# Sigmoid attention with the scores laid out by keys, as three f16 products, and the context as the stationary side of the output product

### What does this kernel compute?

```python
Qp = einsum('bqd,ed->bqe', Q, Wq) + bq          # Q is the normalized x; 64 features
Kp = einsum('bkd,ed->bke', K, Wk) + bk          # K and V are ctx_1024
scores = einsum('bqe,bke->bqk', Qp, Kp) / sqrt(128)
scores = where((K_mask == 1)[:, None, :], -inf, scores)
alpha = sigmoid(scores)
x = x + einsum('bqk,bkv->bqv', alpha, V)
```

### Which lines change?

The scores are made with 125 keys on partitions and the 56 queries in columns. The context and the folded queries are each split into two f16 parts, high and low, and the scores are the sum of three f16 products per block of keys (high and high, high and low, low and high), in one PSUM accumulation that begins with the query bias, spread over all keys by a product with a constant matrix. ScalarE casts the high part of the context, VectorE subtracts for the low part, one sample ahead. The sigmoid then leaves the weights in the layout that the output product wants: the twelve transposes, the copy of the output and its turn go. In the output product the context is stationary and the weights move, so that it comes out in the layout of `xT`. The transposed context is refilled after it has been split. In layer 2, TensorE gets 176 waits on the semaphore of the first load of queries ahead of its loop.

```diff
 (scores, TensorE)
-                reach(pe, sig_done, k, 2, j)
-                for m in range(3):
-                    last = nc.tensor.matmul(psum[0:LQ, m, 0:500], qk[j][:], ctxT[j][:, m * 500:(m + 1) * 500],
-                                            start=True, stop=True)
+                reach(pe, sig_done, k, 2, j - 1)
+                for a in range(2):
+                    bank = psum[0:KT, 2 * j + a, 0:HALF_T * LQ].rearrange("p (t q) -> p t q", t=HALF_T)
+                    nc.tensor.matmul(bank, share[:], qbias[j][:].unsqueeze(1).broadcast_to([D, HALF_T, LQ]),
+                                     start=True, stop=False, skip_group_check=True)
+                    for n in range(HALF_T):
+                        t = HALF_T * a + n
+                        for x, (c, q) in enumerate(((0, 0), (0, 1), (1, 0))):
+                            last = nc.tensor.matmul(bank[:, n, :], cT[j][c][:, t * KT:(t + 1) * KT], qk[j][:, q, :],
+                                                    start=False, stop=n == HALF_T - 1 and x == 2, skip_group_check=True)
 (output, TensorE)
-                    last = nc.tensor.matmul(psum[0:LQ, O_BANK, 0:D], alpha[i][:, t, :], cx[i][:, t, :],
+                    last = nc.tensor.matmul(psum[:, O_BANK + i, 0:LQ], cx[i][:, t, :], alpha[i][:, t, :],
                                             start=t == 0, stop=t == NT - 1)
 (step, TensorE)
-                    if not first:
-                        transposes(k, j)
                     scores(k, j)
-                    if not (isinstance(k, int) and k == 0):
-                        turn(k, j)
                     if not first:
                         output(k, j)
 (ahead of the loop, TensorE)
-            for b in range(B):
-                last = nc.tensor.matmul(psum[0:LQ, 0, b:b + 1], qT[:, b * LQ:(b + 1) * LQ], bk[:],
-                                        start=True, stop=True)
+                nc.tensor.matmul(psum[:, c, 0:CH], bk_wide[:], qT[:, c * CH:(c + 1) * CH],
+                                 start=True, stop=True).then_inc(qb_ready, 1)
 (ScalarE)
+            def context(k, j):
+                act.wait_ge(ctxT_in[j], (k + 1) * 16)
+                reach(act, s_ready, k, 2, j - 1)
+                nc.scalar.activation(cT[j][0][:], ctxT[j][:], ACT.Copy).then_inc(c_hi, 1)
...
+                    if not last:
+                        context(*((k, 1) if j == 0 else (k + 1, 0)))
                     reach(act, s_ready, k, 2, j + 1)
-                    nc.scalar.activation(
-                        sig[j][0:LQ, :].rearrange("q (a n) -> q a n", a=3), psum[0:LQ, S_BANKS, 0:500],
-                        ACT.Sigmoid, bias=bias[j][:], scale=SCALE).then_inc(sig_done, 1)
-                    if not first:
-                        leave(k, j)
+                    nc.scalar.activation(sig[j][:].rearrange("p (a t) q -> p a (t q)", a=2),
+                                         psum[0:KT, 2 * j:2 * j + 2, 0:HALF_T * LQ], ACT.Sigmoid,
+                                         scale=SCALE).then_inc(sig_done, 1)
 (VectorE)
+            def context(k, j):
+                reach(dve, c_hi, k, 2, j + 1)
+                reach(dve, s_ready, k, 2, j - 1)
+                nc.vector.tensor_tensor(cT[j][1][:], ctxT[j][:], cT[j][0][:], ALU.subtract).then_inc(c_lo, 1)
...
+                nc.vector.tensor_tensor(alpha[j][:], sig[j][:],
+                                        keep[:, 2 * k + j, :].unsqueeze(2).broadcast_to([KT, NT, LQ]),
+                                        ALU.mult).then_inc(alpha_done, 1)
 (refill of the transposed context, SyncE)
-                        reach(sp, s_ready, k, 2, j + 1)
+                        reach(sp, c_lo, k, 2, j + 1)
                         sp.dma_start(ctxT[j][:], ctxT_d[2 * k + j + 2]).then_inc(ctxT_in[j], 16)
 (key_softmax_attention, TensorE, ahead of the loop; lead=176)
+            for _ in range(lead):
+                pe.wait_ge(qx_in[0], 16)
             over_pairs(pe, step)
```

More of the change, by code:

```diff
@@ L182, in _, with sigmoid_attention @@
                 nc.vector.tensor_scalar(dst[:], dst[:], gamma, beta, ALU.mult, ALU.add).then_inc(done, 1)
-def sigmoid_attention(ph, xT, xnT, ctxT_d, ctx_d, mask_d, wqT_d, bq_d, wk_d, bk_d, ident, psum, ahead=()):
+def sigmoid_attention(ph, xT, xnT, ctxT_d, ctx_d, mask_d, wqT_d, bq_d, wk_d, bk_d, psum, ahead=()):
     SCALE = float(D) ** -0.5
-    DK = 64
+    DK, HALF_T = 64, NT // 2
     nc = ph.nc
@@ L197, in sigmoid_attention @@
         wqT, wk, bq, bk = sb("wqT", [D, DK]), sb("wk", [DK, D]), sb("bq", [DK, 1]), sb("bk", [DK, 1])
+        bk_wide, share = sb("bk_wide", [DK, D]), sb("share", [D, KT], F16)
         masked = sb("masked", [KT, B, NT], I32)
         keep = sb("keep", [KT, B, NT])
-        qT, qkT, qb = sb("qT", [DK, T]), sb("qkT", [D, T]), sb("qb", [LQ, B])
-        qk, bias = [sb(f"qk{i}", [D, LQ]) for i in range(2)], [sb(f"bias{i}", [LQ, 1]) for i in range(2)]
+        qT, qkT, qb = sb("qT", [DK, T]), sb("qkT", [D, 2, T], F16), sb("qb", [D, T], F16)
@@ L202, in sigmoid_attention @@
+        qk, qbias = [sb(f"qk{i}", [D, 2, LQ], F16) for i in range(2)], [sb(f"qbias{i}", [D, LQ], F16) for i in range(2)]
         ctxT = [sb(f"ctxT{i}", [D, LK]) for i in range(2)]
+        cT = [[sb(f"cT{i}{x}", [D, LK], F16) for x in ("hi", "lo")] for i in range(2)]
         cx = [sb(f"cx{i}", [KT, NT, D]) for i in range(2)]
-        sig = [sb(f"sig{i}", [D, LK]) for i in range(2)]
+        sig = [sb(f"sig{i}", [KT, NT, LQ]) for i in range(2)]
         alpha = [sb(f"alpha{i}", [KT, NT, LQ]) for i in range(2)]
-        y = [sb(f"y{i}", [D, D]) for i in range(2)]
@@ L208, in sigmoid_attention @@
-        weights_in, mask_in, keep_done, cleared = sem("weights_in"), sem("mask_in"), sem("keep_done"), sem("cleared")
-        q_ready, q_done, qk_ready, qk_done, qb_ready, qb_done = map(
-            sem, ("q_ready", "q_done", "qk_ready", "qk_done", "qb_ready", "qb_done"))
+        weights_in, mask_in, keep_done, const_done = sem("weights_in"), sem("mask_in"), sem("keep_done"), sem("const_done")
+        q_ready, q_done, qk_ready, qk_done, qb_ready, qb_hi, qb_done = map(
+            sem, ("q_ready", "q_done", "qk_ready", "qk_done", "qb_ready", "qb_hi", "qb_done"))
@@ L211, in sigmoid_attention @@
         ctxT_in = [sem(f"ctxT_in{i}") for i in range(2)]
         cx_in = [sem(f"cx_in{i}") for i in range(2)]
-        picked, s_ready, sig_done, sigT_ready, alpha_done, o_ready, y_done, yT_ready, x_done = map(
-            sem, ("picked", "s_ready", "sig_done", "sigT_ready", "alpha_done", "o_ready", "y_done", "yT_ready",
-                  "x_done"))
+        c_hi, c_lo, qk_hi = sem("c_hi"), sem("c_lo"), sem("qk_hi")
+        picked, s_ready, sig_done, alpha_done, o_ready, x_done = map(
+            sem, ("picked", "s_ready", "sig_done", "alpha_done", "o_ready", "x_done"))
@@ L216, in sigmoid_attention @@
         PEELED = 2
-        S_BANKS, T_BANKS, O_BANK, Y_BANK = slice(0, 3), slice(3, 6), 6, 7
+        O_BANK = 4
         block = ctx.enter_context(ph.block())
@@ L248, in _ @@
                                  start=True, stop=True).then_inc(q_ready, 1)
+            pe.wait_ge(const_done, 2)
             for c in range(NCH):
@@ L252, in _ @@
                                  start=True, stop=True).then_inc(qk_ready, 1)
-            for b in range(B):
-                last = nc.tensor.matmul(psum[0:LQ, 0, b:b + 1], qT[:, b * LQ:(b + 1) * LQ], bk[:],
-                                        start=True, stop=True)
-            last.then_inc(qb_ready, 1)
+                nc.tensor.matmul(psum[:, c, 0:CH], bk_wide[:], qT[:, c * CH:(c + 1) * CH],
+                                 start=True, stop=True).then_inc(qb_ready, 1)
             pe.wait_ge(qk_done, NCH)
-            pe.wait_ge(qb_done, 1)
@@ L260, in transposes @@
-            def transposes(k, j):
-                i = 1 - j
-                reach(pe, sig_done, k, 2, j)
[L264 to L268, removed]
+            pe.wait_ge(qb_done, NCH)
             def scores(k, j):
-                pe.wait_ge(ctxT_in[j], (k + 1) * 16)
+                reach(pe, c_lo, k, 2, j + 1)
@@ L277, in scores @@
                 last.then_inc(s_ready, 1)
[L279 to L283, removed]
             def output(k, j):
@@ L289, in output @@
                 pe.wait_ge(cx_in[i], (k + j) * 16)
-                reach(pe, y_done, k, 2, j - 1)
+                reach(pe, x_done, k, 2, j - 2)
                 for t in range(NT):
-                    last = nc.tensor.matmul(psum[0:LQ, O_BANK, 0:D], alpha[i][:, t, :], cx[i][:, t, :],
+                    last = nc.tensor.matmul(psum[:, O_BANK + i, 0:LQ], cx[i][:, t, :], alpha[i][:, t, :],
                                             start=t == 0, stop=t == NT - 1)
@@ L305, in _ @@
             over_pairs(pe, step, PEELED)
-            transposes(NPAIR, 0)
-            turn(NPAIR, 0)
             output(NPAIR, 0)
-            turn(NPAIR, 1)
         @block.scalar
@@ L316, in _ @@
```

(81 more changed lines are left out.)

### Where does the old version spend its time?

One profiled execution on the slowest core, in us unless ns is written; L12 is line 12 of the kernel. 1 busy time (PEld: TensorE's weight loads), 2 busy tenths in 40 slices (PEclk: granted clock), 3 DMA queues, 4 the chain that ended last, 5 costly groups with the idle time before them and its releaser, 6 DMA issues. The chain is left out here.

```text
span 4190.3 us, 102801 instructions
## 1 busy us (share of the span) xinstructions
PE 3734.1 (89%) x35756; PEld 2596.3 (62%) x35756; DVE 2728.3 (65%) x5149; ACT 2271.2 (54%) x4737; POOL 1566.2 (37%) x1063
## 2 busy tenths in 40 slices
PE   6776669999999587899999999999869999999868
PEld 3554546666666365588888888888525555555546
DVE  2111528888888743688888888888266667777653
ACT  2112337777777343466666666666235666666623
POOL 0001527777777442232333332332022333333234
PEclk9888889999999798899999999999978999999979
DMA  4444133333333112522112111211322222222302
GB/s 123 138 140 129 49 94 100 94 91 99 96 89 92 61 31 53 194 68 71 59 63 70 66 65 56 70 66 37 150 56 73 69 78 73 73 73 73 103 25 57
DMA packets 224026, 342.39 MB, mean 82 GB/s; under 512 B 26207, under 2 KB 157020, under 8 KB 223102
## 3 DMA queue, kind: packets, MB, share of 16 engines
q1 hardware_dynamic: 211582, 323.73, 26.3%
q0 software_dynamic: 6720, 13.78, 1.3%
q10 hardware_dynamic: 5568, 2.75, 0.3%
HBM read 210.11 MB, written 40.83 MB: 60 GB/s over the span
## 5 line engine op out<-in xcount | busy, mean ns | idle before, releaser
L1274 ACT ACTIVATE a_pThi<-psum 125x512 f16<-125x512 f32 x672 | 380.6, 601 | 430.9 <-PE psum L1155 430.9
L1840 DVE TENSOR_REDUCE a_tops<-psum 112x2 f32<-112x1000 f32 x384 | 444.0, 1195 | 173.5 <-PE psum L1607 173.5
L1376 DVE TENSOR_REDUCE a_tops<-psum 128x1 f32<-128x500 f32 x672 | 435.9, 678 | 100.1 <-PE psum L1142 100.1
L935 DVE TENSOR_REDUCE a_ntop<-psum 125x16 bf16<-125x896 f32 x384 | 417.2, 1086 | 127.0 <-PE psum L745 120.3
L880 POOL TENSOR_TENSOR a_f<-a_p 125x896 f32<-125x896 f32 x192 | 400.6, 2086 | 212.9 <-ACT a_p L824 212.5
L1173 PE MATMUL psum<-a_vhi,a_pThi 125*128 125x128 f16 x2688 | 474.1, 219 | 0.4 <-DVE a_a L1357 0.4
L1173 PE MATMUL psum<-a_vhi,a_pTlo 125*128 125x128 f16 x2688 | 472.6, 219 | 0.0
L1173 PE MATMUL psum<-a_vlo,a_pThi 125*128 125x128 f16 x2688 | 472.2, 219 | 0.0
L1736 ACT ACTIVATE a_p<-psum 125x448 f32<-125x448 f32 x768 | 375.7, 541 | 164.1 <-PE psum L1644 159.5
L1142 PE MATMUL psum<-a_cThi,a_qx 128*128 128x500 f16 x1344 | 431.8, 376 | 18.5 <-issue 14.8
L824 ACT ACTIVATE a_p<-psum 125x448 f32<-125x448 f32 x768 | 375.5, 541 | 122.2 <-PE psum L753 117.6
(11 more groups left out here) (368 smaller groups left out, 8124.9 us busy)
## 6 DMA issues: line engine op xcount, KB each, us to landing
a_ctxT<-in_ctxT SPq DMA_DIRECT2D x96, 750.0 KB, 4.4
a_ks<-a_khi SPq DMA_DIRECT2D x512, 93.8 KB, 2.1
a_ks<-a_klo SPq DMA_DIRECT2D x384, 93.8 KB, 2.1
sa_ctxT<-in_ctxT SPq DMA_DIRECT2D x32, 750.0 KB, 15.3
sa_cx<-in_ctx SPq DMA_DIRECT2D x32, 750.0 KB
a_cx<-in_ctx SPq DMA_DIRECT2D x32, 750.0 KB
qx_scratch<-a_stage SPq DMA_DIRECT2D x4, 3584.0 KB, 10.8
a_qx<-qx_scratch SPq DMA_DIRECT2D x32, 448.0 KB, 3.4
```

Source lines behind the costliest of these rows:

```text
L935: nc.vector.tensor_reduce(ntop[s % 2][:].rearrange("p (a h) -> p a h", a=2), psum[0:KT, 2 * (s % 2):2 * (s % 2) + 2, 0:HALF].rearrange("p ...
L1274: nc.scalar.activation(pT[s % 2][0][:, 4 * i:4 * i + 4, :].rearrange("p t n -> p (t n)"), psum[0:KT, T_BANK + i, :], ACT.Copy).then_inc(hi ...
L1376: nc.vector.tensor_reduce(tops[:, s, m:m + 1], psum[:, m, 0:500], AX.X, ALU.max).then_inc(tops_done, 1)
L1840: nc.vector.tensor_reduce(tops[0:QTOP, 2 * half:2 * half + 2, i, m], psum[0:QTOP, pair_at(n):pair_at(n) + 2, 0:500], AX.X, ALU.max).then_i ...
```

### What were the times without the change?

| what | value |
|---|---|
| time, median of 3 runs | 4188.56 us (4187.55 to 4189.92) |
| profiled execution, its own time | 4192.19 us |
| its span in the trace | 4190.3 us |
| busy TensorE, VectorE, ScalarE | 3734.1, 2728.3, 2271.2 us |
| sigmoid attention, first score product to last addition | 45.8 to 395.5 us |
| TensorE busy from 200 to 300 us, mean granted clock | 76.31 of 100 us, 0.85 |
| DMA from 200 to 300 us | 133 GB/s, 45% of the engines' time |

### Did it help?

Run time stayed within half a per cent, up by 0.27%.

The changed kernel takes 4197.69 us (median of 20 runs, 4186.24 to 4222.42) against 4190.15 us for the kernel before (median of 20 runs of its own beside them). The ratio is 1.0027, with an interval of 1.0014 to 1.0040: 0.27% slower, about 11 us. (The medians are 7.5 us apart. The means, 4201.7 and 4190.7 us, are 11 us apart, because six runs of the changed kernel took more than 4209 us.) The prediction had said 4186 us, and no change within 0.2% as the likeliest outcome.

A forecast was written before the change was run, and what follows sets the result against it. The prediction took the context transfers, not TensorE, to bound the changed stage. Its terms, -2.5 us (first refill), -1 (last output), -4 (output waits) and +5 (176 waits), summed to -2.5 us: 4186 us, range 4168 to 4206.

The forecast's parts named there:

- the transfers of the context set the pace of the stage: Sigmoid attention: 750 KB transposed and 750 KB plain context per sample, about 2.3 and 7.6 us, make 10.9 us with the pause.
- nothing would hide the 176 waits: Ahead of the third attention's first product, which begins as its queries land: the waits add their full cost, 5 us.
- the price of a wait: Ahead of layer 2's loop: about 30 ns for each of 176 waits, estimated from a 65 ns pair; 5 us.
- its rival: Strongest way to a slower kernel: waits at 65 ns cost 11 us, loops behind moved code 6 us; 4205 us; slower 0.23.
- 7.5 us of gains at the ends: Ends of the sigmoid attention and its output waits: 2.5 us, 1 us and 4 us saved.
- an earlier first refill: Start of the sigmoid attention: first context refill asked for about 2.5 us earlier than 50.75 us.
- shorter waits of the queue for outputs: DMA queue in the sigmoid attention: 4 us of its 12.2 us of waiting for outputs come back.
- behind the last output: End of the sigmoid attention: copy and turn of the output go, saving about 1 us.
- shorter TensorE work: Sigmoid attention: twelve f32 transposes and the output's copy and turn go per sample; nearly all the saving turns into waiting.

### Why was the prediction wrong?

**The outcome and its main cause.** The kernel became 0.27% slower (0.14 to 0.40%), about 11 us, where no change had been forecast. The main cause is 9.5 us of waits ahead of the third attention (that of layer 2). Between the folded queries and its first score product the trace shows 74.25 us instead of 64.80 us, and with the waits taken out 64.77 us. The recast sigmoid attention of layer 0 (the stage, below) did not pay for them: it took 366.27 us instead of 363.36 us when its buffers lay at the same place as before.

**What was right.** The prediction said that the transfers of the context set the pace of the stage, and that other arithmetic would change little there. With the plain-context buffers at equal places the changed stage was, in one profiled run of each kernel, 7.8 us longer (322.93 against 315.14 us, buffers at a multiple of 256 bytes), 2.9 us longer (366.27 against 363.36 us, 128 bytes past one) and 0.6 us longer (383.51 against 382.89 us, 192 bytes past one). Moving those buffers alone changed the stage of the kernel before from 363.36 to 315.14 or 382.89 us. It was also right that nothing would hide the 176 waits.

**The step that failed first: the price of a wait.** It was set at about 30 ns, half of the 65 ns that a one-column load and product took as a pair, and 5 us in all. Measured, it is 9.45 us / 176 = 54 ns; the 176 waits are 88 instructions in the trace, at 107 ns each. The prediction had 65 ns only in its rival. The half of a pair of other instructions was no bound for a wait, and the trace of the kernel before did have satisfied waits of TensorE to read, recorded with 51 ns each, as in this row (shortest, median and longest in ns):

```profile
L2666 PEldq EVENT_SEMAPHORE  x99: 51/51/51, 461.7 to 4157.4; - x99
```

**The step that failed second: 7.5 us of gains at the ends.** The prediction counted 2.5 us for an earlier first refill, 4 us for shorter waits of the queue for outputs, and 1 us behind the last output. The first refill did go out 2.4 us earlier (48.36 against 50.75 us). But TensorE sets the pace of the first samples, and its work had become longer and not shorter. It was busy for 20.00 us from 60 to 80 us in both kernels, at a granted clock of 1.00 before and 0.50 after, and a sample took 9.5 us there instead of 7.2 us. With the buffers at the same place as before, the first refill went out at 48.08 us and the fourth refill of the plain context at 81.52 us instead of 78.26 us: the lead had become a lag of 3.3 us. The last output came 3.3 us late as well (392.51 against 389.16 us). The waits of the queue for outputs over the whole stage, from which 4 us were to come back, went from 12.2 to 20.5 us, and to 23.2 us at the same place. Behind the last output, the copy and the turn are gone, but from the start of the last products to the next stage it is 416.36 - 409.37 = 7.0 us instead of 396.27 - 389.16 = 7.1 us. At equal place (128 bytes past a multiple of 256) the stage was 2.9 us longer, not 7.5 us shorter. With 2.9 us for the stage and 9.5 us for the waits the kernel would be some 12 us slower. The runs at that place measured 0.15% (0.04 to 0.27%), 2 to 11 us; in the profiled one the stages that the change does not touch were 5 us shorter than in the kernel before, for a reason that is not known.

**What the prediction did not see: the place of the buffers.** The new tiles moved the two buffers of the plain context by 64 bytes relative to a multiple of 256. Their 512-byte packets went from 29.6 to 32.8 ns on the mean. The same move alone made the kernel before 0.61% slower (0.39 to 0.83%) and its stage 382.89 us. How much of the 11 us it is in the changed kernel is not settled. The stage took 383.51 us in one run of the changed kernel and 375.01 us in the one without waits. It took 354.15 us in a third, whose buffers lay exactly 256 bytes further, and that kernel was as fast as the one before (ratio 1.0000, 0.9988 to 1.0012), with all of the waits; this third run was on another chip than the second. The profiled run of the changed kernel was 19 us above its median, so its 20 us of extra stage time are more than a usual run has.

**The premise behind it: shorter TensorE work.** The prediction said that the shorter TensorE work would turn into waiting. In a window of 200 us TensorE was busy 169.87 us instead of 150.05 us, at a granted clock of 0.50 instead of 0.87: the stationary side of each of the 24 output passes now has 128 columns instead of 56, and a load of it took 331 ns instead of 169 ns on the mean. Beyond the first samples it cost little while the transfers were slower still. It became the limit as soon as they were not: with the buffers at a multiple of 256 the changed kernel had TensorE busy for 200.00 of 200 us, and the kernel before, there at a clock of 0.95 and 163.79 us, was the faster of the two by 7.8 us in the stage.

**Why the waits are there.** Without them the changed kernel was 2.07% slower: the loop of layer 2 took 1314.38 us instead of 1230.17 us, with the same instructions. The kernel before had 1233.70 us and no waits. So the code that the change adds ahead of this loop would cost it 84 us, and the waits buy that back for 9.5 us. The trace shows what the loop does without them: from 1950 to 2850 us it loads 99 packets of instructions, 16 KB each, where the changed kernel and the kernel before load none, and TensorE stands idle for some 4 us in each turn of 82 us, with one of the loads in each pause. These pauses are 53 of the 84 us. The prediction's rival, that loops behind the moved code lose 6 us, did not come true here: with the waits ahead of it, the loop does not load its code again. Which places of the code make the loop load it again is not shown.

### What carries over to other kernels?

Before the arithmetic of a stage is recast, find out what a sample's turn waits for; where the transfers set the turn, look at their packets first, and at the address that the buffer has in the compiled program. In this kernel 128 unused bytes ahead of two buffers gave 1.2%, while the recast arithmetic gave nothing that the runs can tell from their spread. Look at the first samples apart from the steady ones: another engine can set the pace there. After any change of the tiles, compare the packet times of untouched transfers, and after any change of the code, the time of untouched loops and the packets of instructions in them.

### What did the runs show of the hardware that was not expected?

The time of a 512-byte packet goes with the place in on-chip memory of the buffer that it is written into: at a multiple of 256 bytes 97 to 98% of the packets took at most 27 ns, 128 bytes past one 88 to 90%, and 192 bytes past one 18 to 27%, in both kernels. The Trainium skill, page "DMA: Bandwidth & Descriptors", section "How a descriptor splits into AXI transactions", says that a descriptor which does not start at a multiple of 256 bytes begins with a transaction from the boundary below, whose unused bytes still cost; the trace agrees in direction, with means of 27.3, 29.4 and 33.0 ns in the kernel before (from 46 to 340 us). The section speaks of bytes that are fetched; here it was the start of what is written that differed. The turn of a sample grew by more than the packets: in the kernel before, from the first sigmoid to the last over 31 turns, from 9.0 us (buffers at a multiple of 256) to 10.5 us (128 bytes past one), by 17%, while the mean packet grew by 7%. What makes up the rest is not known.

Waits on a semaphore that has been reached cost TensorE 107 ns an instruction, and so 54 ns a wait: 176 in a row became 88 instructions of two waits each and took 9.45 us, though each is recorded with 51 ns.

A loop's time can hang on where its code lies. The same loop took 1230.17 us where no instructions were loaded from 1950 to 2850 us, and 1314.38 us, 88 instructions further ahead, where 99 packets of them were.

TensorE kept the lower of its two levels, a granted clock of 0.50, from 50 us to the end of the changed stage, and with the buffers at a multiple of 256 also in the window in which it was busy for 200.00 of 200 us. In the profiled run the clock was 1.00 from 42 to 46 us, during the f32 projections of 448 columns. It was 0.50 from 50 us on, after a pause in which TensorE was busy for 1.41 of 4 us, and it stayed there through 20.00 busy microseconds of 20 (from 60 to 80 us). The kernel before had 0.85 to 0.92 in the windows of the same stage (0.95 with its buffers at a multiple of 256) with fewer busy microseconds, in products of 128 to 500 columns. A busy share near 100% in the profile was thus no sign of a full clock.
